# Four-layer residual/norm kernel: diagonals read from PSUM, adds a turn later, coefficients and products reordered in the middle stage

## The diff under test

GpSimd's addition of a round of squares moves from the end of its turn to the start of the next, behind a wait for that turn's summed kernels. VectorE reads the diagonals from the PSUM banks of the products, one bank while ScalarE copies the other, instead of from the copies in SBUF. The coefficients of a group's two kernels are computed at the end of its own turn instead of at the start of the next. TensorE's second layer-0 product `l0(1)` goes ahead of the turned kernels, `yprod(1)` takes its former place, and `yprod(2)` is split into its two halves around `l1(2)` and `l1(3)`. VectorE's list is reordered to suit.

```diff
 # tensor
-            def yprod(c):
+            def yprod(c, of=(0, 1)):
...
             if B:
                 yprod(0)
+            if A:
+                l0(1)
             if C:
                 k_turned()
             if nearly:
                 block_sums(1)
+            if B:
                 yprod(1)
-            if A:
-                l0(1)
             if C:
                 l1(0)
                 l1(1)
-            if B and not nearly:
-                yprod(1)
+            if B:
+                yprod(2, (0,))
             if C:
                 l1(2)
                 l1(3)
             if B:
-                yprod(2)
+                yprod(2, (1,))
                 mprod(0)
 # scalar
             def m_out():
                 act.wait_ge(m_made, 2 + CH * (g + 1))
                 for k in range(2):
+                    if k:
+                        act.wait_ge(mnn_ok, 8 * g + GRP)
                     copy(m[:, 2 * k:2 * k + 2, :, :].rearrange("p i k n -> p (i k n)"), mp[k][:]).then_inc(m_ok, 1)
 
             def less_diagonal():
-                for i in range(GRP):
-                    act.wait_ge(mnn_ok, 8 * g + GRP + i + 1)
+                act.wait_ge(m_ok, 2 * (g + 1))
+                for i in (2, 3, 0, 1):
+                    act.wait_ge(mnn_ok, 8 * g + (7 + i if i < 2 else GRP))
 # gpsimd
-            last = ga is None and g is None
+            last, nearly = ga is None and g is None, ga is None and g is not None and gp is not None
+            delayed = (rounds[0] - 1,) if rounds and rounds[0] else ()
+            if gp is not None and not last:
+                pool.wait_ge(k_ok, GRP * (gp + 1))
+            for r in delayed:
+                add_round(r)
             root_a(0)
...
             root_a(3)
-            for r in rounds[:1]:
-                add_round(r)
+            if nearly:
+                add_round(rounds[0])
 # vector
             def diagonals():
 
-                dve.wait_ge(m_ok, 2 * (g + 1))
-                for k, sign in enumerate((1.0, -1.0)):
-                    for i in range(GRP):
-                        nc.vector.tensor_tensor_reduce(out=(a_l, a_g)[k][:, i, :], in0=m[:, i, k, :], in1=s.ident[:],
...
+                def pair(half, k):
+                    for i in (2 * half, 2 * half + 1):
+                        at = (i % 2) * 256 + k * P
+                        nc.vector.tensor_tensor_reduce(out=(a_l, a_g)[k][:, i, :], in0=mp[half][:, at:at + P],
+                                                       in1=s.ident[:], scale=(1.0, -1.0)[k], scalar=0.0, op0=ALU.mult,
+                                                       op1=ALU.add, accum_out=mnn[:, i, k:k + 1]).then_inc(mnn_ok, 1)
+
+                dve.wait_ge(m_made, 2 + CH * (g + 1))
+                pair(1, 0)
+                pair(1, 1)
+                dve.wait_ge(m_ok, 2 * g + 1)
+                pair(0, 0)
+                pair(0, 1)
+                dve.wait_ge(mnn_ok, 8 * g + 6)
+                nc.vector.tensor_scalar(q_l[:], mnn[:, :, 0], 2.0, EPS * EPS, ALU.mult, ALU.max).then_inc(q_ok, 1)
...
-            if C:
-                coefficients()
             if A:
                 xw_lo_(1)
...
             if B:
                 y_lo(0)
+            if A:
+                stats_a(0)
+                residual_a(1)
             if C:
                 kt_lo()
             if nearly:
                 invert(0, 2)
-            if A:
-                stats_a(0)
+            if B:
+                y_lo(1)
             if C:
                 residual_b(0)
                 residual_b(1)
-            if A:
-                residual_a(1)
-            if B:
-                y_lo(1)
-            if C:
                 residual_b(2)
                 residual_b(3)
...
             if B:
                 kernel_g()
+                coefficients()
```

More of the change, by code:

```diff
@@ L1209, in yprod @@
                     pe.wait_ge(ht_lo_ok, GRP * (g + 1))
-                for k, u in enumerate((u_l, u_g)):
+                for k in of:
+                    u = (u_l, u_g)[k]
                     if c == 0:
@@ L1718, in coefficients @@
             def coefficients():
-                n = 3 * gp
-                dve.wait_ge(kl_ok, GRP * (gp + 1))
+                n = 3 * g
+                dve.wait_ge(kl_ok, GRP * (g + 1))
                 nc.vector.tensor_tensor(deg[:, 0, :], r_l[:], deg[:, 0, :], ALU.mult).then_inc(sm_ok, 1)
-                dve.wait_ge(kg_ok, GRP * (gp + 1))
+                dve.wait_ge(kg_ok, GRP * (g + 1))
                 dve.wait_ge(sm_ok, n + 1)
@@ L1775, in turn @@
                         sums.low_part(dve, i - 1)
-                    if i == 0:
-                        coefficients()
                     if i == TAIL["k_sum"]:
```

## What the kernel has to compute

```python
# layer 0 (graph convolution over the 512 columns): out = An^T (x W) + bias
x = _layernorm(x + _L0_gnn_ref(x, adj, L0_gnn_bias), axis=-1)
# layer 1 (two kernels over the 128 rows of a batch)
z_l = h @ W_lang.T;  z_g = h @ W_grav.T;  v = h @ W_V.T
zn  = z_l / max(norm(z_l), EPS)
A_l = relu(zn @ zn.T) * not_eye
A_g = exp(-max(sq + sq.T - 2 * z_g @ z_g.T, 0) / (2 * sigma**2)) * not_eye
K   = w_l * row_stochastic(A_l * adj) + (1 - w_l) * row_stochastic(A_g * adj)
x = _layernorm(x + (K @ v) @ W_O.T, axis=-1)
```

## Baseline

| what | before |
|---|---|
| time, median of 3 runs | 1536.53 us (1536.26 to 1537.41) |
| the profiled execution: its time, its span | 1532.57 us, 1530.8 us |
| PE busy in the span | 1431.6 us (94%) |
| DVE / ACT / POOL busy | 76% / 55% / 39% |
| PE busy in 707 to 758 us, inside the middle stage | 49.47 of 51.00 us, granted clock 1.00 |
| DVE / ACT / POOL busy there | 36.16 / 24.67 / 15.87 us |

### Its profile

The page is one execution under the profiler, slowest core; times in us unless marked ns, Lnnn a source line. Parts: engine busy times, 40 slices in busy tenths (PEclk is TensorE's granted clock), DMA queues, the critical chain, the costliest instruction groups (busy, mean ns, idle before and its releaser), DMA issues. The chain is left out here.

```text
span 1530.8 us, 26694 instructions
## 1 busy us (share of the span) xinstructions
PE 1431.6 (94%) x7544; PEld 1201.5 (78%) x7544; DVE 1162.9 (76%) x2945; ACT 844.9 (55%) x1565; POOL 595.2 (39%) x922
## 2 busy tenths in 40 slices
PE   6998996899999999999999999998998987999996
PEld 6887885688888888778888888877887876777774
DVE  5996993566676766776677767766886996999997
ACT  6754873345444454455454554446453873777775
POOL 5960332112221132223312332124160334999996
PEclk9999997899999999999999999999999996999998
DMA  9802953212211223122321223126330771444442
GB/s 359 291 13 104 395 217 110 76 36 76 82 50 46 103 75 110 62 82 75 110 96 59 99 75 110 49 97 230 129 110 28 214 233 28 145 144 144 144 143 104
DMA packets 88028, 185.63 MB, mean 121 GB/s; under 512 B 9888, under 2 KB 10016, under 8 KB 86432
## 3 DMA queue, kind: packets, MB, share of 16 engines
q1 hardware_dynamic: 87968, 184.92, 34.9%
HBM read 134.55 MB, written 50.33 MB: 121 GB/s over the span
## 5 line engine op out<-in xcount | busy, mean ns | idle before, releaser
L952 POOL TENSOR_TENSOR rs_a<-ve_a,neghalf 128x1 f32<-128x1 f32 x64 | 40.1, 627 | 409.1 <-DVE nm_a L946 409.1
L1245 PE MATMUL bank<-wov,ht_hi 128*128 128x512 f32 x512 | 161.9, 397 | 0.0
L236 PE MATMUL bank<-xn_lo,xn_hi 128*128 128x512 f32 (+1 forms) x640 | 154.4, 373 | 7.6 <-DVE v_lo L1642 4.0
L1642 DVE TENSOR_TENSOR y_lo<-bank,y_hi 128x512 fp32r<-128x512 f32 x128 | 84.1, 687 | 86.9 <-ACT y_hi L1389 86.7
L214 ACT ACTIVATE xn_hi<-xn 128x512 fp32r<-128x512 f32 x128 | 80.7, 631 | 97.3 <-DVE xn L207 74.2
L1452 ACT ACTIVATE xo<-xo,nb_b,rs_b 128x512 f32<-128x512 f32 x64 | 52.1, 815 | 132.9 <-POOL nb_b L954 132.9
L1389 ACT ACTIVATE y_hi<-bank 128x512 fp32r<-128x512 f32 x128 | 70.4, 584 | 99.1 <-PE bank L1218 94.7
L219 DVE TENSOR_TENSOR xn_lo<-xn,xn_hi 128x512 fp32r<-128x512 f32 x128 | 115.7, 904 | 9.4 <-ACT xn_hi L214 9.2
L227 PEld LDWEIGHTS bank<-xn_hi 128*128 128x128 f32 x512 | 96.6, 193 | 19.5 <-ACT xn_hi L214 1.7
L1218 PE MATMUL bank<-ht_hi,u_lang 128*128 128x512 f32 x320 | 109.6, 391 | 0.8 <-issue 0.7
L2004 PE MATMUL bank<-an_hi,xw_hi 128*128 128x512 f32 x256 | 105.8, 413 | 4.1 <-ACT an_hi L768 2.9
(11 more groups left out here) (262 smaller groups left out, 4109.9 us busy)
## 6 DMA issues: line engine op xcount, KB each, us to landing
xw_dram<-stage SPq DMA_DIRECT2D x64, 256.0 KB, 5.2
stage<-xw_dram SPq DMA_DIRECT2D x64, 256.0 KB, 2.7
stage<-in_x SPq DMA_DIRECT2D x64, 256.0 KB, 2.8
between<-xo SPq DMA_DIRECT2D x64, 256.0 KB, 2.1
xres<-between SPq DMA_DIRECT2D x32, 512.0 KB, 6.7
x_at<-between SPq DMA_DIRECT2D x64, 256.0 KB, 2.9
xin<-between SPq DMA_DIRECT2D x64, 256.0 KB, 2.7
out<-xo SPq DMA_DIRECT2D x64, 256.0 KB, 2.0
```

The source lines that it names most:

```text
L236: mm = self.nc.tensor.matmul(out, h[:, c * P:(c + 1) * P], l[:, a:b], start=(i == 0 and c != 1), stop=False, skip_group_check=True)
L952: nc.gpsimd.tensor_tensor(root, var_eps, neghalf, ALU.pow).then_inc(root_ok, 1)
L1245: mm = nc.tensor.matmul(yp[i % 2][:], ht[a][:, c, i, :], wov[b][:, c, :], start=(c == 0 and n == 0), stop=(c == CH - 1 and n == 2))
L1642: nc.vector.tensor_tensor(lo, full, hi.bitcast(F32), ALU.subtract).then_inc(done, 1)
```

## Timing with the edit

New time over old: 0.9879, so faster.

| | before | after |
|---|---|---|
| time, median of 4 runs | 1536.63 us (1536.26 to 1537.41) | 1518.36 us (1515.62 to 1519.97) |
| ratio, 95% interval | | 0.9879 (0.9861 to 0.9896) |
| the profiled execution: its time, its span | 1532.57, 1530.8 us | 1515.62, 1513.9 us |

The kernel is 18.3 us faster, 1.2%, inside the range and on the forecast side.

What follows compares the result with a forecast made beforehand. The prediction took TensorE to bound the middle stage, so only its waits could be won. 15.5 us for two waits plus 2 us for pipelines, less 3 us for a new wait, made 14.5 us less: 1522 us, range 1513 to 1533.

Steps and rivals of the forecast that it cites:

- the forecast side: Whole kernel: the prediction called it faster, with chance 0.82, against 0.11 for within 0.2% and 0.07 for slower.
- The first wait: TensorE, middle stage: the turned kernels wait for the summed kernels, 6.9 us in 11 turns; predicted to go.
- earlier sums: VectorE: coefficients leave the head of its turn, so the sum comes about 1 us sooner, against 0.54 us idle.
- 2.7 us of matmuls in front of the turned kernels: TensorE: l0(1), some 2.7 us of matmuls, now stands ahead of the turned kernels, against 0.54 us of idle time.
- The second wait: TensorE: the third turned input waits for the low part of the first, 6.7 us in 7 turns; predicted to go.
- an earlier start of the diagonals: VectorE: diagonals start some 1.2 us earlier, since they no longer wait for ScalarE's copies.
- freedom from GpSimd's adds: VectorE: two diagonals that took 0.87 and 1.36 us while GpSimd added squares should take 0.28 us.
- the two waits: TensorE, middle stage: waits for summed kernels and for the first turned input's low part; about 15.5 us in 13 full turns.
- 2 us more for the matmuls behind them: TensorE, middle stage: matmul pipelines no longer drain, a further gain of 2 us.
- The new wait: TensorE comes sooner to yprod(3), which needs low parts of yprod(2) ending at about 745.0 us; 3 us taken off the gain.
- The way to the other side: Moved adds hold VectorE, delay GpSimd's roots; norms and yprod(3) over 1.5 us late in 13 turns; near 1541 us; slower 0.07.

## Review

### Why the prediction was right

**What bounds the stage.** It said that TensorE bounds the middle stage and that the change could win only TensorE's idle time. That held: with both of its listed waits gone, a full turn takes 47.71 us, and in the middle stage TensorE is outside its busy time for 2.33 us of 707.5, against 17.05 of 726.5 before. Every kernel tried whose full turns have no listed wait of TensorE, whatever parts of the change it has, takes 47.7 to 47.8 us a turn, the last full one apart. The floor that TensorE's own work sets is a little lower: 47.55 us, the last full turn of the changed kernel, with the same 248 matmuls and no wait between them.

**The main cause.** Two waits of TensorE vanished. One, for the summed kernels, cost 0.72 us in each of 14 full turns, some 10 us in all (48.27 against 47.55 us in turns without adds). The other, for the low part of the first turned input, stood only in the ten turns in which GpSimd adds squares: 1.35 us in seven turns with four adds, about 0.26 us in three with three, again some 10 us. A new short wait, below, takes back some 2 us. Together with 0.9 us in the last turn that makes the 19.0 us by which the stage became shorter in the profile; the medians of the times differ by 18.3 us.

**The first wait.** The prediction gave two reasons why it should go: earlier sums, since the coefficients leave the head of VectorE's list, and 2.7 us of matmuls in front of the turned kernels. With the coefficients moved alone, and with the products reordered alone, turns without adds took 47.75 and 47.73 us, so either is nearly enough, and the second adds nothing to the length of a turn. Neither is free: the coefficients leave some 0.2 us of this wait, and the reordered products bring the new one.

**The second wait.** It gave two reasons there too: an earlier start of the diagonals, and freedom from GpSimd's adds (both together put at up to 2.5 us; its own rows add up to 2.9). The second was the cause. With the adds moved alone, the diagonals still started 1.23 us late behind ScalarE's copies and the wait was gone in all turns; turns that had no adds never had the wait. GpSimd's adds hold VectorE: with both inputs in SBUF, in turns with four adds two diagonals took 0.87 and 1.36 us instead of 0.28, in turns with three one took 0.87. With the diagonals read from PSUM alone the adds ran across all eight and every one took 0.29 us. So the PSUM source helped by taking one input out of SBUF; whether its earlier start alone, with the holds still there, would have been enough was not tried. The trace of before, which the prediction read for the durations, could have told it that the wait stood in the turns with adds alone.

The Trainium skill, page "SBUF — State Buffer", section "Who interferes with whom", says that a VectorE instruction with two SBUF inputs contends with a GpSimd instruction that reads SBUF, and one with at most one SBUF input (outside two-port modes) does not. The traces agree: 1.36 us beside the adds with both inputs in SBUF, 0.29 us beside them with one from PSUM.

**The terms that were mis-sized.** The prediction put the two waits at 15.5 us, and 2 us more for the matmuls behind them: 17.5 us. They were worth some 20 us. It read idle time from the list of waits, 0.54 and 0.99 us a turn, where the lengths of turns give 0.72 and 1.35; the list leaves out the short second wait in the turns with three adds; and it took 13 full turns where there are 14. It didn't count the last turn, 0.9 us.

**The new wait.** 3 us were taken off for a new wait at `yprod(3)`, TensorE's product that needs the low parts VectorE makes of `yprod(2)`. That is about what it cost. TensorE before and after the change at that place:

```profile
746.02 0.28 PE L1231 MATMUL bank<-y_hi,ht_lo 128*128 128x256 f32 x1
746.14 0.40 PE L1218 MATMUL bank<-ht_hi,u_lang 128*128 128x512 f32 x1
746.38 0.40 PE L1218 MATMUL bank<-ht_lo,u_lang 128*128 128x512 f32 x1
```

```profile
690.69 0.28 PE L1232 MATMUL bank<-y_lo,ht_hi 128*128 128x256 f32 x1
690.81 0.28 PE L1232 MATMUL bank<-y_hi,ht_lo 128*128 128x256 f32 x1
691.01 0.50 PE L1219 MATMUL bank<-ht_hi,u_lang 128*128 128x512 f32 x1
691.34 0.39 PE L1219 MATMUL bank<-ht_lo,u_lang 128*128 128x512 f32 x1
```

From the last row ahead of `yprod(3)` to the second row of it TensorE takes 0.53 us instead of 0.36. No idle bracket shows it, since the rows overlap, but it is 0.17 us in 13 turns, 2.2 us, and in the last turn the list has a wait of 1.2 us there. The last full turn has no such wait, and takes 47.55 us instead of 47.71.

The size came out, but not for the reason given, so it is partly luck. The prediction took 745.0 us, the end of both low parts, as the time from which `yprod(3)` can run, 1.1 us ahead of its start at 746.14 before. Its first half needs only the first of the two, which ended at 744.43, so the margin was 1.7 us. TensorE came 0.65 us sooner after the `a_s` transposes of its turn, which would have fitted into it. But the low part came 1.0 us later (25.6 us after these transposes instead of 24.6), where the prediction had it move the same way as TensorE, only less: in the new order `l1(2)` and `l1(3)`, from which the norms ahead of it are made, start 1.3 us later in the turn. With the products reordered alone it came just as late, and with the coefficients and adds moved and the old order of products it came at 24.1 us.

**The way to the other side.** The prediction feared that the moved adds hold VectorE early in the turn, 1541 us. In the change they do not: they meet only operations with an input from PSUM or with a single tensor input, and none of these took longer than elsewhere. The fear was real, though: with the adds started when the kernels are ready instead of when they are summed, nearly 4 us earlier by VectorE's list, the kernel took 1535.6 us and nothing was won. What was named as delayed, the roots and `yprod(3)`, was not what suffered: it was the coefficients and the low part `ht_lo(3)` behind them.

### What to carry to other kernels

Look in which turns a wait occurs before asking what causes it: a wait that stands only in the turns with another engine's extra work points at that work. GpSimd's long elementwise operations belong beside VectorE operations that read PSUM; here tiny VectorE operations with two SBUF inputs were held as long as large ones. Where several cures of one wait are made at once, they do not add up: two waits here were worth some 20 us, and either half of the change that treats each of them once brought nearly all of the 18 us won. A list of idle time shows less than a wait costs, and a short wait not at all; the distance from start to start in the timeline shows both.

### What the runs showed of the hardware that was not expected

Two coefficient operations of 8 and 4 columns took 1.28 and 1.15 us beside GpSimd's adds, instead of 0.17 and 0.22: about the length of one add (1.3 us and more), whatever their own size. One of them, a tensor-scalar operation on 128x8, has a single tensor input. The same page of the Trainium skill says in the same section that tensor-scalar operations can enter a two-port mode, and so can contend, when their operands meet certain conditions. The run agrees, in that it was held in every turn with four adds. Not every one is: in the changed kernel two tensor-scalar operations of one column stand beside the adds, and took 0.15 and 0.14 us there as elsewhere.

GpSimd itself lost little: its four adds took 5.67 us beside held diagonals, 5.60 us beside diagonals from PSUM and 5.86 us beside the held coefficients and sums. In the kernel before only two of the eight diagonals were held in a turn with four adds, one behind each of two adds, and the diagonal between them took 0.28 us.
